# Last chunk's probabilities transposed by one instruction and placed by GpSimd; bias loaded as four rows; TensorE products added near the end

## The edit

Four things. Chunk 3 is handled as chunks 0 to 2 (one transpose on VectorE, four copies on GpSimd). GpSimd places chunk 1 before `with_condition(3)` and no longer after it. The gate bias is an array of 4 rows in place of 96; three transfers from ScalarE's queue put it at rows 0, 32 and 64 of `gb_in`, which VectorE zeroes first. Two products of zeros are issued after each of two low products of the last LSTM, steps 28 and 29, the first pair once the first LSTM's last g gate is done.

```diff
--- before.py
+++ after.py
@@ -42,7 +42,7 @@
     W_PARTS = ((W1, W3), (W3, NW))
     WARM = 7
     EARLY = 8
-    LAST_TURN = 6
+    LAST_TURN, BETWEEN = 6, 2
     TOP = 14
     LAST_X3 = 0
 
@@ -125,7 +125,7 @@
         ld_small, ld_wv = sem("ld_small"), sem("ld_v_weights")
         ld_qk = [sem("ld_q_weights"), sem("ld_k_weights")]
         ld_wh, ld_wx, ld_gb = sem("ld_wh"), sem("ld_wx"), sem("ld_gate_bias")
-        stored, warm_zero = sem("stored"), sem("warm_zeroed")
+        stored, warm_zero, gb_zero = sem("stored"), sem("warm_zeroed"), sem("gate_bias_zeroed")
         table_loaded = sem("table_loaded")
         cols_zero, cols_ready = sem("gate_cols_zeroed"), sem("gate_cols_ready")
         ones_ready, probT_zero = sem("ones_ready"), sem("probT_zero")
@@ -137,7 +137,7 @@
         v_ps, v_ready = sem("v_in_psum"), sem("v_ready")
         s_ps, sm_max, sm_d, sm_e = sem("scores_in_psum"), sem("max_ready"), sem("scores_less_max"), sem("exp_ready")
         sm_sum, sm_rcp, sm_2, sm_prob = sem("sum_ready"), sem("reciprocal_ready"), sem("softmax2_ready"), sem("prob_ready")
-        close_ready, pT_placed, pT_ready, o_ps = sem("probT_close_ready"), sem("probT_placed"), sem("probT_ready"), sem("attn_in_psum")
+        close_ready, pT_placed, o_ps = sem("probT_close_ready"), sem("probT_placed"), sem("attn_in_psum")
         x1_first, x1_ready = sem("x1_first_pair_ready"), sem("x1_ready")
         abs_ready, ident_ready = sem("abs_ready"), sem("identity_ready")
         abs_row, abs_max_ready = sem("abs_sums_in_psum"), sem("abs_max_ready")
@@ -167,7 +167,6 @@
 
             chunk(1)
             sp.dma_start(small[:, :], small_in).then_inc(ld_small, 16)
-            sp.dma_start(gb_in[:, :, :], gate_bias_in).then_inc(ld_gb, 16)
             sp.dma_start(wv[:, :, :], wv_in).then_inc(ld_wv, 16)
             chunk(2)
             chunk(3)
@@ -225,7 +224,7 @@
                 pool.wait_ge(gb_chain, 2 * n + 2)
                 nc.gpsimd.tensor_copy(gate_bias[rows, :, :], gb_rest[rows, :, :]).then_inc(gb_chain, 1)
 
-            pool.wait_ge(ld_gb, 16)
+            pool.wait_ge(ld_gb, 48)
             nc.gpsimd.tensor_copy(gate_bias[:, :, :], gb_in[:, :, :]).then_inc(gb_chain, 1)
             bias_rest(0)
             bias_rest(1)
@@ -238,10 +237,11 @@
             pool.wait_ge(with_v1, 3)
             pool.wait_ge(probT_zero, 1)
             placed(0)
+            placed(1)
             with_condition(3)
             pool.wait_ge(with_v1, NC)
-            placed(1)
             placed(2)
+            placed(3)
 
             def pair(h, p):
                 return h[:, 2 * (p % 2):2 * (p % 2) + 2, :]
@@ -272,6 +272,9 @@
 
             for which in range(2):
                 act.dma_start(wqk[:, which, :], wqk_in[:, which, :]).then_inc(ld_qk[which], 16)
+            act.wait_ge(gb_zero, 1)
+            for row in range(0, 96, 32):
+                act.dma_start(gb_in[row:row + NGATE, :, :], gate_bias_in).then_inc(ld_gb, 16)
             act.wait_ge(warm_zero, 1)
             nc.scalar.activation(table_probe[:, :], warm[:, 0:1], ACT.Exp).then_inc(table_loaded, 1)
 
@@ -414,6 +417,7 @@
         @block.vector
         def _(dve):
             nc.vector.memset(warm[:, :], 0.0).then_inc(warm_zero, 1)
+            nc.vector.memset(gb_in[:, :, :], 0.0).then_inc(gb_zero, 1)
 
 
             def row_max(c):
@@ -454,14 +458,6 @@
                 nc.vector.tensor_tensor(prob[:, g, :], sc_d[:, g, :],
                                         p1[:, g].unsqueeze(2).to_broadcast([P, CG, S]),
                                         ALU.subtract).then_inc(sm_prob, 1)
-
-            def transposed(c, js):
-                g = slice(c * CG, (c + 1) * CG)
-                dve.wait_ge(sm_prob, c + 1)
-                dve.wait_ge(probT_zero, 1)
-                for j in js:
-                    q = slice(j * S, (j + 1) * S)
-                    nc.vector.transpose(probT[q, g, q], prob[q, g, :]).then_inc(pT_ready, 1)
 
             def transposed_close(c):
                 g = slice(c * CG, (c + 1) * CG)
@@ -603,7 +599,7 @@
             transposed_close(2)
             less_first(3)
             scale_down_bits()
-            transposed(3, range(GB))
+            transposed_close(3)
             residual(0, slice(0, S), x1_ready)
             residual(1, slice(0, EARLY), x1_first)
             nc.vector.memset(L1.c, 0.0).then_inc(state_zero, 1)
@@ -748,7 +744,7 @@
                 last.then_inc(s_ps, 1)
 
             def attend(c):
-                pe.wait_ge(pT_placed, GB * (c + 1)) if c < NC - 1 else pe.wait_ge(pT_ready, GB)
+                pe.wait_ge(pT_placed, GB * (c + 1))
                 pe.wait_ge(v_ready, c + 1)
                 if c == 0:
                     pe.wait_ge(q_ready, NC)
@@ -935,6 +931,9 @@
                     pe.wait_ge(v_ready, NC)
                     pe.wait_ge(wlo_ready, 1)
                 lstm_low(L3, a - 4)
+                if a - 4 == S - 4:
+                    pe.wait_ge(L1.g_r, S)
+                    keep_clock(BETWEEN, END_BANK)
                 if a - 4 == S - 2:
                     keep_clock(LAST_TURN, END_BANK)
                 next_bias(L1, k, 1)
@@ -958,6 +957,8 @@
                 lstm_high(L3, a - 3)
                 rnn_low(a - 1)
                 lstm_low(L3, a - 3)
+                if a - 3 == S - 3:
+                    keep_clock(BETWEEN, END_BANK)
                 next_rnn_bias(k)
                 next_bias(L3, k - 1, 1)
                 lstm_high(L1, a + 1)
@@ -984,11 +985,10 @@
         return np.concatenate([w.reshape(D, -1, D) for w in ws], axis=1)
 
     cond_jg = cond.reshape(B // GB, GB, D).transpose(1, 0, 2).reshape(B, D)
-    gate_bias = np.zeros((96, 3, D), a["L1_b"].dtype)
-    for row in range(0, 96, 32):
-        gate_bias[row:row + NGATE, 0] = a["L1_b"].reshape(NGATE, D)
-        gate_bias[row:row + NGATE, 1] = a["L3_b"].reshape(NGATE, D)
-        gate_bias[row, 2] = a["L2_b"]
+    gate_bias = np.zeros((NGATE, 3, D), a["L1_b"].dtype)
+    gate_bias[:, 0] = a["L1_b"].reshape(NGATE, D)
+    gate_bias[:, 1] = a["L3_b"].reshape(NGATE, D)
+    gate_bias[0, 2] = a["L2_b"]
     arrays = {
         "xT_in": a["x"].transpose(2, 0, 1),
         "small_in": np.concatenate([cond.T, cond_jg.T] + [column(a[n]) for n in ("bq1", "bk1", "bq2", "bk2", "alpha", "bv")], axis=1),
```

## What the kernel has to compute

```python
B, S, D = 64, 32, 128                      # x is 64 x 32 x 128, cond is 64 x 128, float32

def block0(X1, X2):                        # attention of 32 tokens in each of the 64 sequences
    X1e = broadcast(X1[:, None, :], (B, S, D)); X = concatenate([X1e, X2], -1)
    A = softmax((X2@Wq2+bq2) @ (X2@Wk2+bk2).T * s) - alpha * softmax((X1e@Wq1+bq1) @ (X1e@Wk1+bk1).T * s)
    return A @ (X @ Wv + bv)

def lstm(x, h0, Wx, Wh, b):                # 32 steps, gates i, f, o, g of 128 columns each
    a = x_t @ Wx + b + h @ Wh
    c = sigmoid(f) * c + sigmoid(i) * tanh(g); h = sigmoid(o) * tanh(c)

def rnn(x, h0, Wx, Wh, b):                 # 32 steps
    h = tanh(x_t @ Wx + b + h @ Wh)

x = x + block0(cond, x)
x = x + lstm(x, cond, L1...)
x = x + rnn(x, cond, L2...)
x = x + lstm(x, cond, L3...)
```

## Baseline

| what | value |
|---|---|
| time, median of 3 runs | 113.12 us (112.82 to 113.77) |
| the profiled execution: its own time, its span | 113.94 us, 112.2 us |
| PE busy, DVE busy, ACT busy, POOL busy | 91%, 77%, 61%, 28% |
| mean granted TensorE clock, share of full speed | 0.976 |
| tenths of the granted clock in the last four of 40 slices (from 101.0 us) | 9, 5, 9, 6 |
| tenths of PE busy in the same four slices | 5, 9, 6, 0 |
| chain that ended last: DVE, PE, ACT, DMA | 49%, 28%, 8%, 6% |
| transfer of `gate_bias_in`: size, issue to landing | 144.0 KB, 4.1 us |
| GpSimd's `with_condition(3)` (L206): start, length | 17.35 us, 1.05 us |

### One profiled run, no edit

One profiled execution on the slowest core, in us unless ns is written; L12 is line 12 of the kernel. 1 busy time (PEld: TensorE's weight loads), 2 busy tenths in 40 slices (PEclk: granted clock), 3 DMA queues, 4 the chain that ended last, 5 costly groups with the idle time before them and its releaser, 6 DMA issues.

```text
span 112.2 us, 3967 instructions
## 1 busy us (share of the span) xinstructions
PE 102.5 (91%) x1464; PEld 87.2 (78%) x1464; DVE 86.7 (77%) x441; ACT 68.9 (61%) x347; POOL 31.5 (28%) x65
## 2 busy tenths in 40 slices
PE   6989999997989999999999999999999999895960
PEld 2536579896868898988989889898988989674820
DVE  0006999986888898989889898898988989885352
ACT  4182888954347686666867657686666867656130
POOL 7879468500101303032030311303033030321110
PEclk9999999999999999999999999999999999999596
DMA  2999000000000010010010000010010010000000
GB/s 68 263 288 374 25 0 0 6 3 0 0 9 3 0 29 23 0 29 3 23 26 6 23 6 23 0 32 23 0 29 0 26 29 3 23 6 23 23 10 13
DMA packets 4163, 4.13 MB, mean 37 GB/s; under 512 B 720, under 2 KB 3376, under 8 KB 4144
## 3 DMA queue, kind: packets, MB, share of 16 engines
q1 hardware_dynamic: 3856, 3.76, 10.8%
q10 hardware_dynamic: 288, 0.13, 0.4%
HBM read 2.84 MB, written 1.05 MB: 35 GB/s over the span
## 4 chain that ended last, share of the span: by engine, by line
DVE 49%; PE 28%; ACT 8%; DMA 6%; issue 5%; SPq 2%
DVE ig_fc L622 13%; DVE bank L628 12%; DVE hlo L661 6%; DMA xT<-xT_in 6%; DVE h L642 5%; PE bank L811 5%; PE bank L796 5%; DVE hhi L634 5%; ACT gates L350 4%; PE bank L759 4%; DVE x_run L654 4%; PE bank L724 3%; PE bank L734 3%; DVE h2lo L648 3%; PE bank L805 2%
## 5 line engine op out<-in xcount | busy, mean ns | idle before, releaser
L796 PE MATMUL bank<-x_run,WXs 128*128 128x128 f32 x256 | 39.1, 290 | 0.6 <-DVE x_run L654 0.6
L796 PEld LDWEIGHTS bank<-x_run,WXs 128*128 128x128 f32 x256 | 33.1, 196 | 1.4 <-DVE x_run L654 1.0
L350 ACT ACTIVATE gates<-bank 128x128 f32<-128x128 f32 x64 | 17.7, 277 | 14.6 <-PE bank L811 12.7
L622 DVE TENSOR_TENSOR ig_fc<-gates,bank 128x128 f32<-128x128 f32 x64 | 18.3, 287 | 8.2 <-ACT bank L359 7.8
L805 PE MATMUL bank<-hhi,WHhi 128*128 128x64 f16 x248 | 23.2, 194 | 0.8 <-DVE hhi L634 0.8
L256 POOL TENSOR_TENSOR x_run<-x_run,h 128x128 f32<-128x128 f32 x15 | 7.4, 491 | 56.4 <-DVE h L642 56.4
L805 PE MATMUL bank<-hhi,WHlo 128*128 128x64 f16 x248 | 22.9, 193 | 0.0
L375 ACT ACTIVATE bank<-bank 128x64 f32<-128x64 f32 x64 | 13.3, 208 | 11.8 <-DVE bank L628 9.6
L805 PEld LDWEIGHTS bank<-hhi,WHhi 128*128 128x128 f16 x248 | 17.9, 98 | 2.3 <-DVE hhi L634 1.6
L811 PE MATMUL bank<-hlo,WHhi 128*128 128x64 f16 x248 | 17.9, 195 | 1.6
L805 PEld LDWEIGHTS bank<-hhi,WHlo 128*128 128x128 f16 x248 | 17.1, 98 | 0.4
(11 more groups left out here) (100 smaller groups left out, 162.8 us busy)
## 6 DMA issues: line engine op xcount, KB each, us to landing
out<-x_run SPq DMA_DIRECT2D x15, 64.0 KB, 1.6
xT<-xT_in SPq DMA_DIRECT2D x3, 256.0 KB, 6.5
WH<-wh_in SPq DMA_DIRECT2D x1, 576.0 KB, 7.6
WX<-wx_in SPq DMA_DIRECT2D x1, 576.0 KB, 8.6
xT<-xT_in SPq DMA_DIRECT2D x2, 128.0 KB, 3.1
wv<-wv_in SPq DMA_DIRECT2D x1, 256.0 KB, 5.1
gb_in<-gate_bias_in SPq DMA_DIRECT2D x1, 144.0 KB, 4.1
wqk<-wqk_in ACTq DMA_DIRECT2D x2, 64.0 KB, 3.3
```

The costliest lines, as they stand in the source:

```text
L350: nc.scalar.activation(L.gates[:, 0:2, :], pair_cols(L.banks[(t // 2) % 2], 0, 2, t % 2), ACT.Sigmoid, scale=unscale).then_inc(L.if_r, 1)
L622: nc.vector.tensor_tensor(L.igfc[:, :, :], L.gates[:, 0:2, :], L.g_and_c, ALU.mult).then_inc(L.igfc_r, 1)
L796: last = mm(bank[L.banks[p % 2]][:, g * PB:(g + 1) * PB], WXs[:, L.w0 + g, :], x_of(p), start=False, stop=False, skip_group_check=True)
```

## Timing with the edit

The edit cost 0.87% of the run time.

| kernel | median us (lowest to highest, runs) | ratio to before, 95% interval | profiled execution: time, span, granted clock |
|---|---|---|---|
| before | 113.16 (112.82 to 113.77, 8) | 1 | 113.94, 112.2, 0.976 |
| after | 114.27 (113.86 to 114.55, 8) | 1.0087 (1.0064 to 1.0110) | 113.86, 112.1, 0.994 |

The kernel became 1.1 us slower. So the traces are compared stage by stage, not by their spans.

The account below looks back on a forecast made before the run. The kernel was taken as one chain from end to end, each edit counting only where the chain passes it: -0.35 + 0.35 - 1.05 + 0.4 = -0.65 us, so 112.5 us, 8 times in 10 between 111.7 and 113.5.

Parts of the forecast that it names:

- Bias loading, -0.35 us: At the start: fewer bias rows and one issue fewer give back TensorE's 0.34 us wait for the value weights, -0.35 us.
- Placement, +0.35 us: Before the last attend: chunk 3's copies follow chunk 2's, so its data, needed at 22.4 us, comes at 22.8, +0.35 us.
- way to the other side: Clock falls anyway, chunk 3's addition holds up VectorE's softmax: placement costs 0.9, zeros 0.4, about 114.3 us; over 1% slower: 0.10.
- VectorE's time saved there is not on the chain: At the placement of chunk 3's probabilities: the time VectorE saves shortens nothing, no gain counted.
- The clock, -1.05 us: At the end: products of zeros keep the clock up, -0.95 us in the last LSTM's x products, -0.1 in the recurrent ones.
- The pairs in the way, +0.4 us: Near the end: the first pair of zeros delays the RNN's x product, the second the last bias product, +0.4 us together.

## Afterwards

### Why the prediction was wrong

The forecast was 112.5 us; it came out at 114.27, on the other side of 113.16. The main cause: how the last two chunks' probabilities reach their places now costs 0.9 to 1.1 us ahead of the recurrences, and two pauses of VectorE, which came with its shortened instruction stream, cost another 0.42 us within them. With the placement put back alone, which took both away, the kernel took 112.82 us, 1.45 less. The largest part of the 1.8 us between forecast and time is another one: the 1.05 us that keeping the clock up was to save, which most executions never lost.

- **Bias loading, -0.35 us: mis-sized.** The prediction took the 0.34 us for which TensorE waited for the value weights as gained. That wait did vanish, and three profiled kernels with the new loading reached the last values projection at 16.49 to 16.74 us, not 17.07. But four others reached it at 17.05 to 17.17. In two of these TensorE's first eight products took 2.76 and 2.98 us against 2.44 in the changed kernel: they ran longer at their slow pace (0.63 us each in place of 0.38), the granted clock rising at 5.9 and 6.1 us in place of 5.0. In the other two GpSimd's additions held a product of VectorE (0.95 and 1.06 us in place of 0.22), and TensorE waited 0.30 and 0.41 us for it. The loading alone measured 113.05 us, ratio 0.9988 (0.9968 to 1.0008). The Trainium skill ("TensorE: Matmul & The Clock Gate", section "What's actually happening") says that what watches TensorE's activity runs free and "doesn't reset when your kernel starts"; the differing lengths of the first eight products, 2.32 to 2.98 us with this loading, agree with it.
- **Placement, +0.35 us: the step that failed, and that turned the sign.** The prediction counted only chunk 3's copies, which now wait behind chunk 2's, and took chunk 2's transposed probabilities as unmoved by GpSimd's new order. They moved: GpSimd's addition, now at 18.26 us, held VectorE's scaling of the condition for 1.03 us in place of 0.22, and the transpose stands behind it. From the last values projection to the first gates 8.24 us became 9.11 (9.08 and 9.01 in two more kernels with the same placement). With only GpSimd's order put back it was 8.51, with only chunk 3's direct transposes put back 8.51, with both 8.00: each half costs about 0.5 to 0.6 us by these traces, with a spread of 0.24 between executions of one and the same placement. The prediction had named this block as its way to the other side, with 0.9 us for the placement and 114.3 us in all. The 0.9 us was right. The 114.3 us, so close to 114.27, was luck: it took the clock to fall and the zeros to cost 0.4 us, neither of which happened, had no term for the pauses, and its terms on 113.12 us give 114.4, or 114.1 with the gain at the start. The row that shows the block, a multiplication held for 0.73 us by the same kind of addition, stood in the profile of before. The prediction also read the attend products at 21.43 us as waiting for the copies; the row names no wait, and TensorE came to them from its bias products of 21.03 us. The Trainium skill ("SBUF — State Buffer", section "SBUF: two separate sides") has VectorE and GpSimd share one port pair as "an exclusive lock": of a GpSimd operation and a VectorE operation in a two-port mode or with two inputs in SBUF, the one that starts first holds it for its whole instruction. The trace agrees: the scaling started 0.06 us behind the addition and ended 0.04 us behind it, while a subtraction with one input from a bank (PSUM) took its usual 0.29 us beside the same addition in before.
- **"VectorE's time saved there is not on the chain": true and beside the point.** The time saved is that of three of chunk 3's four transposes. What counted was that VectorE's stream became three records shorter. Two pauses then fell on hidden-state products and made the turns at 74 and 96 us 0.18 and 0.24 us longer. Four idle memsets at the start, more work, took them away from there: 113.73 us, with an interval that just overlaps the changed kernel's.
- **The clock, -1.05 us: right mechanism, wrong base; the largest miss.** The prediction took off the median what one execution had lost. In the profiled executions the clock did stay up at 1.00 where it had been 0.57, and the interval between the last LSTM's steps 29 and 30 fell from 3.08 to 2.25 us, 0.83. The mechanism holds beyond them: by the mean granted clock of each execution it fell in 10 of 63 executions without the products of zeros and in none of 49 with them. But of 47 executions of the kernel before only 7 had the fall (median 113.66 us, the others 113.13), and the profiled execution (113.94 us) happened to be one of that kind. By these numbers the products of zeros bring about 0.1 us on average (an estimate: 7 of 47 times 0.5 us).
- **The pairs in the way, +0.4 us: wrong.** The first pair of products of zeros was to delay the RNN's product from x, the second the last bias product. The RNN's product begins 0.39 us behind the gates ahead of it with the pairs and without, the interval that holds the first pair is 2.26 us in both traces, and that with the second 2.25 as usual. Behind the first pair TensorE still stands idle for 0.50 us (until 103.20 us), waiting for ScalarE.

The sum by what was measured: 0.87 + 0.42 us for placement and pauses, less 0.3 to 0.4 us for loading and pairs together (that kernel's ratio is 0.9965), gives 0.9 to 1.0 us; measured 1.11. The single executions that the stages are read from differ by 0.2 us and more, so this is as close as the traces can come.

### What to carry to other kernels

Before moving a GpSimd operation, list what VectorE does in the time it moves to, look in the profile at hand for which kinds of its instructions are held beside such an operation (here a product of two tiles and a scaling were, reductions and a subtraction from a bank were not), and take each of those as lasting until GpSimd's ends; the delay then runs on through VectorE's order. Before counting a saving seen in one profiled execution, compare that execution's time with the median: a cost that explains why it was slow can't be taken off the median in full. The granted clock of every execution says how often such a fall comes. When a change moves a time and nothing near it explains that, compare the lengths of equal turns: a pause that moves with the number of instructions ahead of it is neither merit nor fault of the change.

### What the runs showed of the hardware

- A pause of VectorE lengthened one turn by 0.18 and one by 0.24 us, at its 319th and 447th recorded instruction, in three kernels with 507 records, and not visibly in five with 510 or 511. Why there, and whether the pause is still taken where VectorE idles, the traces don't tell. That it is the fetching of instructions is argued only, from the distance of 128 and from transfers of 8 KB in an instruction queue (q14) that begin near these places: at 75.12 and 96.69 us in the changed kernel, 0.9 and 0.7 us behind the pauses, and at 73.82 and 95.37 us in the one with four more memsets.
- A VectorE operation with one large input (128 x 64, 0.22 us) took 1.02 or 1.03 us beside a GpSimd addition of 128 x 512 (1.05 us), in all four kernels that had the two side by side. Products of two tiles were held likewise (0.50 to 1.06 us in place of 0.22 to 0.28). Reductions and a subtraction with an input from a bank kept their 0.29 us. GpSimd's copies of 32 x 128, 0.34 us each, held VectorE by 0.2 us at most (0.41 us for a 128 x 128 subtraction that takes 0.24 to 0.30).
- The granted clock fell to half at 103.4 and 103.2 us in the profiled executions of two kernels without the pairs and stayed up in that of a third without them, so one trace of each doesn't say what the pairs do. The mean granted clock of all executions does: at or below 0.979 in 10 of 63 without pairs, at or above 0.990 in all 49 with them. A fall cost 0.66 and 0.83 us in the traces, about 0.5 us in the medians.
